# First tile in four loads, its first products ahead of tile 1's transposes, last evictions on two engines: a pairwise-product kernel on one core

## The chip, the cores and the metric

One core of a Trainium2 chip runs the kernel. The metric is the device time of one execution in microseconds. The kernel before takes 153.96 us (median of 3 runs, 153.94 to 154.0). All loads and stores of tiles are issued by SyncE (SP in the rows), the matmuls run on TensorE (PE; its weight loads are shown as PEld), the copies out of PSUM run on VectorE (DVE) and ScalarE (ACT), and GpSimd (POOL) builds an identity matrix and stores the pairs.

## The reference

The input holds 2048 samples of 27 feature vectors with 128 numbers each, in float32. The output row of a sample is its 27 x 128 numbers unchanged, followed by the 351 dot products of its different features:

```python
interactions = jnp.einsum('bfd,bgd->bfg', embeddings, embeddings)
flat_interactions = interactions[:, _TRIU_I, _TRIU_J]      # i < j: 351 pairs
flat_embeddings = embeddings.reshape(B, -1)
return jnp.concatenate([flat_embeddings, flat_interactions], axis=1)
```

So 28.3 MB are read and 31.2 MB written, and the products are many small ones of 27 x 27.

## The kernel before

A tile is 128 samples, 1.77 MB; there are 16 tiles. Eight slots in SBUF hold tiles (`tile_x`). SP loads tiles 0 to 7 (tile 0 in two halves, L117, the others whole, L104), stores each tile unchanged to the front part of its output rows (L113), and loads tile t + 8 into a slot once its store has landed and its transposes are done.

PE treats a tile in three steps.

- Transposes (`transpose_unit`, L157): a feature's 128 samples x 128 numbers are turned, so that the 128 numbers lie on partitions. The 27 features of a tile go in four lots ("units", 7, 7, 7 and 6), which use two PSUM buffers `tr_ps` in turn; each lot is called a fill. DVE and ACT copy each its half of a lot into `xT` (L230), and PE may fill a buffer again when both copies of its last lot are done (`tr_copied`).
- Products (`gram_products`, L179): two samples at a time, 53 x 52 products. A tile has two calls, g = 0 and 1, with 32 matmuls each in the program; the trace shows 64 pairs of a weight load and a matmul for a call. Call g writes `gram_ps[g]`; DVE evicts g = 0 and ACT g = 1, each with one large copy (L239) and then two small ones (L244) into `gram`, and then releases the buffer (`gram_copied`).
- The turn (`turn`, L192): after four tiles, 26 transposes put the products of those tiles back with samples on partitions; DVE and ACT copy from there the pairs i < j into `pairs` (L261), and POOL stores these (L144).

The order on each engine is the order of the code. PE first does tile 0's transposes, four lots. Then a loop runs four passes (two loops, `r` and `p`, written as loops and not unrolled) over the calls of four tiles each: in front of each call stand two lots of transposes of the next tile, in two arms of a branch (one for p = 0, one for p = 1), and in front of call g = 0 of a pass's first tile also the turn of the four tiles before. In the very first pass there is nothing to turn, and a branch jumps over it (L214). The last turn stands behind the loop. Below, call (m, g) is the call g of the pass's tile m.

Of the kernel before, what the change touches and what calls it, by code (L numbers as in the profile page):

```python
# [17 lines left out]
def build(nc, x, out):  # L18
# [19 lines left out]
    fills = units * (SUPER + 1)  # L38

    tr_cut = [(feats * u + units - 1) // units for u in range(units + 1)]  # L40
    half_cut = [0, tr_cut[units // 2], feats]
    turn_cut = [(firsts * u + units - 1) // units for u in range(units + 1)]
    pair_at = [f * firsts - f * (f - 1) // 2 for f in range(feats)]

    with ExitStack() as ctx:  # L45
# [3 lines left out]
        def sem(name):  # L49
            return ctx.enter_context(nc.semaphore(name))  # L50
# [9 lines left out]

        ident_zero = sem("ident_zero")
        consts_ready = sem("consts_ready")
        first_half = [sem(f"first_half{h}") for h in range(2)]
        x_loaded = [sem(f"x_loaded{s}") for s in range(slots)]
        x_stored = [sem(f"x_stored{s}") for s in range(slots)]
        tr_filled = sem("tr_filled")
# [1 line left out]
        gram_filled = sem("gram_filled")  # L68

        gram_copied = [sem(f"gram_copied{s}") for s in range(2)]  # L70
        block_copied = [sem(f"block_copied{n}") for n in range(2)]
        pairs_stored = [sem(f"pairs_stored{s}") for s in range(2)]

# [27 lines left out]
        @block.sync  # L101
        def _(sp):
            def load(t):
                sp.dma_start(tile_x[t % slots][:], rows(x, t)).then_inc(x_loaded[t % slots], 16)  # L104

            def store(t):
                if t == 0:
                    for h in range(2):
                        sp.wait_ge(first_half[h], 16)
                else:  # L110
                    sp.wait_ge(x_loaded[t % slots], 16 * (t // slots) + (0 if t % slots == 0 else 16))
                dst = rows(out, t)[:, 0:flat].rearrange("p (f d) -> p f d", f=feats)
                sp.dma_start(dst, tile_x[t % slots][:]).then_inc(x_stored[t % slots], 16)  # L113

            for h in range(2):
                f0, f1 = half_cut[h], half_cut[h + 1]
                sp.dma_start(tile_x[0][:, f0:f1, :], x[0:P, f0:f1, :]).then_inc(first_half[h], 16)  # L117
            for t in range(1, slots):
                load(t)
            for t0 in range(0, tiles - slots, SUPER):  # L120
                for t in range(t0, t0 + SUPER):
                    store(t)
                for t in range(t0, t0 + SUPER):
                    sp.wait_ge(tr_filled, filled(tr_fill(t, units - 1)))
                    sp.wait_ge(x_stored[t % slots], 16 * (t // slots + 1))
                    load(t + slots)
            for t in range(tiles - slots, tiles):
                store(t)
            for s in range(min(2, supers)):
                sp.wait_ge(pairs_stored[s], 16 * ((supers - s + 1) // 2))  # L130
            for s in range(slots):
                sp.wait_ge(x_stored[s], 16 * ((tiles - s + slots - 1) // slots))
# [14 lines left out]
        def _(pe):  # L147
# [33 lines left out]
                                                two[:, :, 0:firsts], start=True, stop=True)  # L181
                last.then_inc(gram_filled, 1)

            def turn(first_fill, i, s):
                for g in range(gram_units):
                    pe.wait_ge(gram_copied[g], SUPER * s + SUPER + 1)
                for u in range(units):
                    fill = first_fill + u
                    wait_slot_free(fill, i)
                    for f in range(turn_cut[u], turn_cut[u + 1]):  # L190
                        n = f - turn_cut[u]
                        last = nc.tensor.transpose(tr_ps[fill % 2][:, n // 4, n % 4, 0:used], gram[0:used, :, f],  # L192
                                                   ident[0:used, 0:used])
                    last.then_inc(tr_filled, 1)

            pe.wait_ge(consts_ready, 1)
            for u in range(units):
                pe.wait_ge(first_half[u // 2], 16)
                transpose_unit(0, u, u)
            with pe.Fori(0, rounds) as r:  # L200
                with pe.Fori(0, 2) as p:
                    i = r * 2 + p
                    for m in range(SUPER):
                        for g in range(gram_units):
# [8 lines left out]
                            if m == 0 and g == 0:  # L213
# [3 lines left out]
                                        pe.sem_inc(tr_copied[s], 2 * units // 2)  # L217
                                with pe.Else():
                                    turn(units + 2, i, i - 1)
                            gram_products(m, g, i)  # L220
            turn(turn_fill(supers - 1, 0), 0, supers - 1)

        def run_copies(eng, copy, me):
            def copy_transposes(t, u):
                fill = tr_fill(t, u)
                if u == 0 and t >= 2:
# [3 lines left out]
                copy(xT[t % 2][:, :, f0:f1],  # L230
                     tr_ps[fill % 2][:, me, 0:f1 - f0, :].rearrange("p f b -> p b f")).then_inc(tr_copied[fill % 2], 1)

            def copy_blocks(t, u):
                if u != me:
                    return
                eng.wait_ge(gram_filled, gram_units * t + u + 1)
                t0 = (t % SUPER) * groups + u * gram_unit

                copy(gram[0:used, t0:t0 + gram_unit, :],  # L239
                     gram_ps[u][0:used, :, firsts:half_cols]).then_inc(block_copied[me], 1)  # L240
                eng.wait_ge(block_copied[me], t + 1)
                for h in range(GROUP // HALF):
                    p0 = HALF_ROW * h
                    last = copy(gram[p0:p0 + firsts, t0:t0 + gram_unit, :],  # L244
                                gram_ps[u][p0:p0 + firsts, :, 0:firsts])
                last.then_inc(gram_copied[u], 1)
# [54 lines left out]
```

## Time and profile before

| | before |
|---|---|
| median of 3 runs | 153.96 us |
| profiled execution | 154.02 us, span 152.2 us |
| PE busy | 126.0 us (83%) |
| DVE, ACT busy | 73.6 us, 70.3 us |
| hardware DMA queue | 89.3% of 16 engines' span |
| granted TensorE clock, mean | 0.965 |

The span runs from the first to the last instruction of the program that the profile shows, 1.8 us less than the device time. The digits of the page are tenths of a slice of 3.8 us. A row of the timeline joins equal instructions that follow each other; in brackets stands the idle time ahead of the first, and what ended it.

### The profile page before, as it was taken

What the parts mean: (1) busy time and instruction counts of PE and PEld (TensorE: products, weight loads), DVE (VectorE), ACT (ScalarE), POOL (GpSimd) and SP (SyncE); (2) the same over time, 40 slices, a digit from 0 to 9 for tenths busy, and PEclk for the clock granted to TensorE, in tenths of its full rate; (3) what the DMA queues carried; (4) which work ended last, traced back from release to release, by engine and by line L of the source; (5) the groups of instructions that cost most, each with busy time, mean ns of one, the idle gap of its engine ahead of it and who ended that gap; (6) DMA issues with size and microseconds to landing.
All of it is one profiled execution on the core that took longest, in us unless ns stands there. A gap on an engine that the chain in (4) does not pass through costs nothing.

```text
span 152.2 us, 5811 instructions
## 1 busy us (share of the span) xinstructions
PE 126.0 (83%) x2584; PEld 116.3 (76%) x2584; DVE 73.6 (48%) x178; ACT 70.3 (46%) x153; POOL 3.7 (2%) x10
## 2 busy tenths in 40 slices
PE   0569684977499899999998999999998999998620
PEld 0558674966499789999897899999988999988620
DVE  4042724337026367365564664746655656374320
ACT  3053351543163733745666437375565264744410
POOL 1000000000000002000000010000000100000010
PEclk9999999999659999999999999999999999999995
DMA  4999999999999999999999999999999999999313
GB/s 156 443 429 436 422 418 433 429 414 306 425 426 421 415 432 420 420 421 437 421 421 425 425 418 420 427 432 432 429 418 429 418 416 403 419 418 425 151 73 145
DMA packets 5529, 59.62 MB, mean 392 GB/s; under 512 B 592, under 2 KB 592, under 8 KB 1552
## 3 DMA queue, kind: packets, MB, share of 16 engines
q1 hardware_dynamic: 4752, 56.63, 89.3%
q0 software_dynamic: 768, 2.88, 4.9%
q8 instruction: 6, 0.10, 0.3%
q14 instruction: 3, 0.02, 0.0%
HBM read 28.31 MB, written 31.19 MB: 391 GB/s over the span
## 4 chain that ended last, share of the span: by engine, by line
PE 76%; issue 7%; DMA 6%; ACT 4%; DVE 2%; SPq 1%; POOLq 0%; DVEq 0%
PE gram_ps L179 37%; PE tr_ps L157 31%; PE tr_ps L192 7%; DMA tile_x<-in_x_dram 6%; DVE pairs L261 2%; ACT gram L244 2%; ACT gram L239 1%; ACT xT L230 1%; SPq L117 1%; POOLq L45 0%; DVEq L45 0%; DVEq L254 0%; POOLq L89 0%
## 5 line engine op out<-in xcount | busy, mean ns | idle before, releaser
L157 PE MATMUL tr_ps<-ident,tile_x 128*128 128x128 f32 x432 | 57.2, 286 | 10.3 <-DMA tile_x<-in_x_dram 6.9
L179 PE MATMUL gram_ps<-xT 128*53 128x52 f32 x2048 | 58.8, 216 | 6.3 <-issue 6.3
L179 PEld LDWEIGHTS gram_ps<-xT 128*53 128x53 f32 x2048 | 54.4, 131 | 11.8 <-issue 11.5
L157 PEld LDWEIGHTS tr_ps<-ident,tile_x 128*128 128x128 f32 x432 | 49.4, 146 | 12.8 <-issue 11.2
L230 ACT COPY xT<-tr_ps 128x512 f32<-128x512 f32 x64 | 39.4, 639 | 40.0 <-PE tr_ps L157 39.3
L230 DVE COPY xT<-tr_ps 128x384 f32<-128x384 f32 x64 | 34.5, 557 | 40.6 <-PE tr_ps L157 38.3
L239 DVE COPY gram<-gram_ps 117x416 f32<-117x416 f32 x16 | 9.5, 592 | 22.2 <-PE gram_ps L179 22.2
L239 ACT COPY gram<-gram_ps 117x416 f32<-117x416 f32 x16 | 8.1, 505 | 25.5 <-PE gram_ps L179 25.5
L244 DVE COPY gram<-gram_ps 26x416 f32<-26x416 f32 x32 | 18.7, 584 | 0.8
L192 PE MATMUL tr_ps<-ident,gram 117*128 117x117 f32 x104 | 14.0, 285 | 3.0 <-ACT gram L244 1.7
L244 ACT COPY gram<-gram_ps 26x416 f32<-26x416 f32 x32 | 15.9, 496 | 0.7
L192 PEld LDWEIGHTS tr_ps<-ident,gram 117*128 117x128 f32 x104 | 12.6, 207 | 4.5 <-issue 1.8
L261 DVE COPY pairs<-tr_ps 128x104 f32<-128x104 f32 (+7 forms) x64 | 9.1, 210 | 7.7 <-PE tr_ps L192 7.2
L261 ACT COPY pairs<-tr_ps 128x88 f32<-128x88 f32 (+9 forms) x40 | 5.7, 207 | 8.6 <-PE tr_ps L192 8.4
L144 POOL DMA_DIRECT2D out_dram<-pairs x4 | 3.0, 743 | 142.9 <-DVE pairs L261 142.9
L279 DVE MEMSET gram_ps<- 32x1024 f32 x2 | 1.8, 912 | 1.2 <-PEq L295 1.0
L230 ACT ACT_TABLE_LOAD x1 | 1.3, 1283 | 0.7 <-PEq L295 0.7
L138 POOL TENSOR_SCALAR_AFFINE_SELECT ident<-ident 128x128 f32<-128x128 f32 x1 | 0.3, 282 | 0.2 <-POOL ident L136 0.2
L136 POOL MEMSET ident<- 128x128 f32 x1 | 0.2, 204 | 0.3 <-POOLq L295 0.3
L295 POOL MEMSET const-float32-0.0<- 128x1 f32 x1 | 0.1, 98 | 0.2 <-issue 0.2
L295 POOL MEMSET const-bfloat16-1.0<- 128x1 bf16 x1 | 0.1, 101 | 0.0
L295 POOL MEMSET const-uint8-127<- 128x1 uint8 x1 | 0.1, 101 | 0.0
(1 smaller groups left out, 0.1 us busy)
## 6 DMA issues: line engine op xcount, KB each, us to landing
out_dram<-tile_x SPq DMA_DIRECT2D x16, 1728.0 KB, 35.8
tile_x<-in_x_dram SPq DMA_DIRECT2D x15, 1728.0 KB, 18.4
out_dram<-pairs POOLq DMA_DIRECT2D x4, 702.0 KB, 12.2
tile_x<-in_x_dram SPq DMA_DIRECT2D x1, 896.0 KB, 4.6
tile_x<-in_x_dram SPq DMA_DIRECT2D x1, 832.0 KB, 6.2
```

Source lines behind the costliest of these rows:

```text
L117: sp.dma_start(tile_x[0][:, f0:f1, :], x[0:P, f0:f1, :]).then_inc(first_half[h], 16)
L138: nc.gpsimd.affine_select(out=ident[:], in_=ident[:], compare_op=ALU.not_equal, fill=1.0, base=0, pattern=[[-1, P]], channel_multiplier=1) ...
L144: pool.dma_start(dst[:, :, flat:flat + n_pairs], pairs[s % 2][:]).then_inc(pairs_stored[s % 2], 16)
L157: last = nc.tensor.transpose(tr_ps[fill % 2][:, half, f - f0, :], tile_x[slot][:, f, :], ident[:])
L179: last = nc.tensor.matmul(gram_ps[g][HALF_ROW * h:HALF_ROW * h + half_rows, q, 0:half_cols], two.rearrange("p b f -> p (b f)")[:, 1:HALF * ...
L192: last = nc.tensor.transpose(tr_ps[fill % 2][:, n // 4, n % 4, 0:used], gram[0:used, :, f], ident[0:used, 0:used])
L230: copy(xT[t % 2][:, :, f0:f1], tr_ps[fill % 2][:, me, 0:f1 - f0, :].rearrange("p f b -> p b f")).then_inc(tr_copied[fill % 2], 1)
L239: copy(gram[0:used, t0:t0 + gram_unit, :], gram_ps[u][0:used, :, firsts:half_cols]).then_inc(block_copied[me], 1)
L244: last = copy(gram[p0:p0 + firsts, t0:t0 + gram_unit, :], gram_ps[u][p0:p0 + firsts, :, 0:firsts])
L261: last = copy(to[:, :, :, pair_at[f]:pair_at[f] + firsts - f], at[:, :, :, f:firsts])
L279: nc.vector.memset(gram_ps[u][32:HALF_ROW, :, :], 0.0).then_inc(gram_copied[u], 1)
L295: nc = bacc.Bacc("TRN2", target_bir_lowering=False, num_devices=1)
```

## The change

Tile 0 is loaded in four pieces, one for each lot of transposes, with a semaphore each. The first call of products of tile 0 is issued ahead of the loop; the loop's own call (0, 0) moves into the branch that holds the turn, so that the first pass jumps over both. Of the last tile's second call, the two small copies are split: ACT makes the large one and one small one, DVE the other, and the last turn waits for both.

```diff
-            for h in range(2):
-                f0, f1 = half_cut[h], half_cut[h + 1]
-                sp.dma_start(tile_x[0][:, f0:f1, :], x[0:P, f0:f1, :]).then_inc(first_half[h], 16)
+            for u in range(units):
+                f0, f1 = tr_cut[u], tr_cut[u + 1]
+                sp.dma_start(tile_x[0][:, f0:f1, :], x[0:P, f0:f1, :]).then_inc(first_part[u], 16)
...
-            def turn(first_fill, i, s):
+            def turn(first_fill, i, s, last=False):
                 for g in range(gram_units):
-                    pe.wait_ge(gram_copied[g], SUPER * s + SUPER + 1)
+                    if last and g == gram_units - 1:
+                        pe.wait_ge(last_copied, 2)
+                    else:
+                        pe.wait_ge(gram_copied[g], SUPER * s + SUPER + 1)
...
             for u in range(units):
-                pe.wait_ge(first_half[u // 2], 16)
+                pe.wait_ge(first_part[u], 16)
                 transpose_unit(0, u, u)
+            gram_products(0, 0, 0)
             with pe.Fori(0, rounds) as r:
...
                                 with pe.Else():
                                     turn(units + 2, i, i - 1)
-                            gram_products(m, g, i)
-            turn(turn_fill(supers - 1, 0), 0, supers - 1)
+                                    gram_products(m, g, i)
+                            else:
+                                gram_products(m, g, i)
+            turn(turn_fill(supers - 1, 0), 0, supers - 1, last=True)
...
+            def copy_last_blocks(t, u):
+
+                t0 = (t % SUPER) * groups + u * gram_unit
+                if u == me:
+                    eng.wait_ge(gram_filled, gram_units * t + u + 1)
+                    copy(gram[0:used, t0:t0 + gram_unit, :],
+                         gram_ps[u][0:used, :, firsts:half_cols]).then_inc(block_copied[u], 1)
+                eng.wait_ge(block_copied[u], t + 1)
+                p0 = HALF_ROW * me
+                copy(gram[p0:p0 + firsts, t0:t0 + gram_unit, :],
+                     gram_ps[u][p0:p0 + firsts, :, 0:firsts]).then_inc(last_copied, 1)
+
             def copy_blocks(t, u):
+                if t == tiles - 1 and u == gram_units - 1:
+                    copy_last_blocks(t, u)
+                    return
```

On PE at the head of the loop, before: the last lot of tile 0's transposes, three branches of the loops, and the arm of p = 0 with its wait for tile 1.

```order
L157 MATMUL tr_ps<-ident,tile_x 128x128 [waits tr_copied1,first_half1]
L157 MATMUL tr_ps<-ident,tile_x 128x128 x5
L200 UNCONDITIONAL_BRANCH
L201 UNCONDITIONAL_BRANCH
L205 COMPARE_AND_BRANCH
L164 ISA
L150 ISA [waits x_loaded1]
L157 MATMUL tr_ps<-ident,tile_x 128x128 [waits tr_copied0]
```

The same place on PE in the changed kernel:

```order
L157 MATMUL tr_ps<-ident,tile_x 128x128 [waits tr_copied1,first_part3]
L157 MATMUL tr_ps<-ident,tile_x 128x128 x5
L179 MATMUL gram_ps<-xT 53x52 [waits gram_copied0,tr_copied1,tr_copied0]
L179 MATMUL gram_ps<-xT 53x52 x31
L204 UNCONDITIONAL_BRANCH
L205 UNCONDITIONAL_BRANCH
L209 COMPARE_AND_BRANCH
L164 ISA
L150 ISA [waits x_loaded1]
L157 MATMUL tr_ps<-ident,tile_x 128x128 [waits tr_copied0]
```

A call of 32 matmuls now stands between tile 0's last transpose and the loop.

On PE at the end of the turn inside the loop, before: the turn's last transposes (L192), its closing branch (L218, where the first pass lands when it jumps over the turn), and the loop's call (0, 0).

```order
L192 MATMUL tr_ps<-ident,gram 128x117 [waits tr_copied1]
L192 MATMUL tr_ps<-ident,gram 128x117 x5
L218 UNCONDITIONAL_BRANCH
L173 ISA
L174 ISA [waits tr_copied1,tr_copied0]
L179 MATMUL gram_ps<-xT 53x52 [waits gram_copied0]
L179 MATMUL gram_ps<-xT 53x52 x31
L205 COMPARE_AND_BRANCH
L150 REGISTER_ALU
```

The same place on PE in the changed kernel:

```order
L195 MATMUL tr_ps<-ident,gram 128x117 [waits tr_copied1]
L195 MATMUL tr_ps<-ident,gram 128x117 x5
L173 REGISTER_ALU
L174 ISA [waits tr_copied1,tr_copied0]
L179 MATMUL gram_ps<-xT 53x52 [waits gram_copied0]
L179 MATMUL gram_ps<-xT 53x52 x31
L222 UNCONDITIONAL_BRANCH
L209 COMPARE_AND_BRANCH
L150 ISA
L157 MATMUL tr_ps<-ident,tile_x 128x128 [waits tr_copied0]
```

The closing branch (now L222) has moved behind the call, so the jump of the first pass passes over the turn and the call.

## Rows read from the trace of the kernel before

**Rows 1.** The page: busy times, slices, DMA queues

```profile
PE 126.0 (83%) x2584; PEld 116.3 (76%) x2584; DVE 73.6 (48%) x178; ACT 70.3 (46%) x153; POOL 3.7 (2%) x10
...
DMA  4999999999999999999999999999999999999313
GB/s 156 443 429 436 422 418 433 429 414 306 425 426 421 415 432 420 420 421 437 421 421 425 425 418 420 427 432 432 429 418 429 418 416 403 419 418 425 151 73 145
...
q8 instruction: 6, 0.10, 0.3%
```

**Rows 2.** Timeline of PE, 4 to 56 us: start, duration, work, idle before

```profile
5.48 4.80 PE L157 MATMUL tr_ps<-ident,tile_x 128*128 128x128 f32 x27 [5.48 <-DMA tile_x<-in_x_dram]
11.71 1.74 PE L157 MATMUL tr_ps<-ident,tile_x 128*128 128x128 f32 x14 [1.43 <-DMA tile_x<-in_x_dram]
13.38 1.78 PE L179 MATMUL gram_ps<-xT 128*53 128x52 f32 x64
...
19.66 0.89 PE L179 MATMUL gram_ps<-xT 128*53 128x52 f32 x26 [1.80 <-issue]
...
26.52 1.14 PE L157 MATMUL tr_ps<-ident,tile_x 128*128 128x128 f32 x9 [2.00 <-issue]
...
32.51 1.58 PE L179 MATMUL gram_ps<-xT 128*53 128x52 f32 x55 [1.08 <-issue]
...
40.13 1.15 PE L179 MATMUL gram_ps<-xT 128*53 128x52 f32 x19 [3.21 <-issue]
...
48.33 1.78 PE L179 MATMUL gram_ps<-xT 128*53 128x52 f32 x64
```

**Rows 3.** DMA queues: q8 in 17.2:18.3 and in 50.9:52.1

```profile
q8 instruction: 1, 0.02, 5.6%
...
q8 instruction: 1, 0.02, 5.8%
```

**Rows 4.** Timeline 136:153, then DMA of 110:111, 144.6:149 and 146:152.2

```profile
136.74 3.44 PE L179 MATMUL gram_ps<-xT 128*53 128x52 f32 x128 [0.18 <-issue]
...
139.19 1.18 DVE L244 COPY gram<-gram_ps 26x416 f32<-26x416 f32 x2
140.23 0.51 ACT L239 COPY gram<-gram_ps 117x416 f32<-117x416 f32 x1 [2.09 <-PE gram_ps L179]
140.77 1.00 ACT L244 COPY gram<-gram_ps 26x416 f32<-26x416 f32 x2
...
141.87 1.72 PE L192 MATMUL tr_ps<-ident,gram 117*128 117x117 f32 x13 [1.69 <-ACT gram L244]
...
146.60 0.71 POOL L144 DMA_DIRECT2D out_dram<-pairs  x1 [26.65 <-DVE pairs L261]
...
out_dram<-tile_x SPq DMA_DIRECT2D x1, 1728.0 KB, 39.4
...
q1 hardware_dynamic: 9, 0.11, 6.1%
...
GB/s 89 0 0 0 89 0 0 89 0 0 0 89 326 353 415 353 380 361 353 380 326 408 353 326 263 64 27 0 27 27 27 27 18 0 0 0 0 0 0 0
...
out_dram<-pairs POOLq DMA_DIRECT2D x1, 702.0 KB, 5.2
```

**Rows 5.** Timeline 0:26, SP and the first copies; landing of tile 0's halves

```profile
0.74 0.86 SPq L117 DMA_DIRECT2D tile_x<-in_x_dram  x2
...
8.62 0.56 DVE L230 COPY xT<-tr_ps 128x384 f32<-128x384 f32 x1 [0.81 <-PE tr_ps L157]
...
tile_x<-in_x_dram SPq DMA_DIRECT2D x1, 896.0 KB, 4.6
tile_x<-in_x_dram SPq DMA_DIRECT2D x1, 832.0 KB, 6.2
```

**Rows 6.** Busy time by stretch: DVE, ACT, POOL behind PE, then clock

```profile
40.10:46.00 5.90, 5.87 (x71) 5.44 (x73) 1.12 (x2) 2.83 (x5) 0.00 (x0) 0.51 1.02 429
...
50.10:140.20 90.10, 87.54 (x1913) 81.15 (x1911) 51.39 (x128) 49.11 (x110) 2.26 (x3) 1.00 1.01 422
```

More of the change, by code:

```diff
@@ L40, in build @@
     tr_cut = [(feats * u + units - 1) // units for u in range(units + 1)]
-    half_cut = [0, tr_cut[units // 2], feats]
     turn_cut = [(firsts * u + units - 1) // units for u in range(units + 1)]
@@ L62, in build @@
         consts_ready = sem("consts_ready")
-        first_half = [sem(f"first_half{h}") for h in range(2)]
+        first_part = [sem(f"first_part{u}") for u in range(units)]
         x_loaded = [sem(f"x_loaded{s}") for s in range(slots)]
@@ L70, in build @@
         gram_copied = [sem(f"gram_copied{s}") for s in range(2)]
+        last_copied = sem("last_copied")
         block_copied = [sem(f"block_copied{n}") for n in range(2)]
@@ L107, in store @@
                 if t == 0:
-                    for h in range(2):
-                        sp.wait_ge(first_half[h], 16)
+                    for u in range(units):
+                        sp.wait_ge(first_part[u], 16)
                 else:
@@ L113, in store @@
                 sp.dma_start(dst, tile_x[t % slots][:]).then_inc(x_stored[t % slots], 16)
-            for h in range(2):
-                f0, f1 = half_cut[h], half_cut[h + 1]
-                sp.dma_start(tile_x[0][:, f0:f1, :], x[0:P, f0:f1, :]).then_inc(first_half[h], 16)
+            for u in range(units):
+                f0, f1 = tr_cut[u], tr_cut[u + 1]
+                sp.dma_start(tile_x[0][:, f0:f1, :], x[0:P, f0:f1, :]).then_inc(first_part[u], 16)
             for t in range(1, slots):
```

## The prediction

> **What bounds the kernel now.** I read the page first, then the timeline of PE, the last 16 us, and the DMA queues by stretch. The page [rows 1] shows two things near their limit: PE is busy 83% of 152.2 us and the 16 DMA engines' digits stand at 9 in all slices from 2 to 37. A third row looks like nothing: queue q8, "instruction", six packets, 0.10 MB, so 16 KB each.
>
> PE's timeline of the first pass through its loop [rows 2] explains that third row. PE stops in the middle of runs of equal work, with 26 pairs of a call of 64 still to do, with 9 of 13 transposes, with 55 pairs, with 19 pairs, for 1.80, 2.00, 1.08 and 3.21 us, and each time the releaser is "issue": nothing that the program waits for. Each stop ends shortly behind a q8 packet (the first of the six lies in 17.2 to 18.3, the sixth in 50.9 to 52.1 [rows 3]). I read this as PE's instructions arriving in 16 KB pieces. Counting slots in the order confirms it: a transpose is two rows of the trace (weight load and matmul), each of the 32 matmuls that the order prints for a call runs as two such pairs, so a call is 128 slots, and each branch, register instruction or separate wait is one. From the first stop to the second lie 53 (rest of the call and its branch) + 31 (the arm with 14 transposes) + 30 (the other arm, jumped over) + 132 (the next call with its control) + 10 = 256 slots; the next two gaps also count to 256. So code that is jumped over counts too. Six packets in all means that passes 2 to 4 fetch nothing: the loop stays on chip after pass 1.
>
> The price of one such page: PE restarts at 19.66, 26.52, 32.51 and 40.13 [rows 2], so 6.86, 5.99 and 7.62 us a page, although the work in a page is only some 4.5 to 5 us. The packets say the same: from the first at 17.2 to the sixth at 50.9 are five steps of 6.74. A piece is thus asked for when the one before it is entered, and it takes that long because the DMA engines are full [rows 1]. Pass 1 is bound by this chain until 40.13; its last call starts at 48.33 and ends at 50.11. From there PE is busy for 87.54 of 90.10 us [rows 6], up to the last products at 140.18 [rows 4].
>
> The end has two strands [rows 4]. PE's strand: last products, ACT's three copies from 140.23 to 141.77, the turn, the copies of pairs, the store issued at 146.60, landed 5.2 later at 151.8. The DMA strand: the last store of a tile, issued at 110.5, lands 39.4 later, at 149.9. In 144.6 to 149.0 the hardware queue has 6.1% of 16 engines, so one engine alone is still at it; from 146 on, the pairs' packets run on nearly all engines until about 150.0, then the rate falls to 27 GB/s, one engine, until about 151.1. That engine first finishes its tile and then its share of the pairs. So PE's strand has about 1.1 us of slack: later by less than that costs nothing, and earlier gains nothing, since the late engine has no idle time to give.
>
> **The change part by part.** The sum is made against the profiled execution, 154.02 us with a span of 152.2 (the median of the runs is 153.96).
>
> Four pieces. The halves landed at 5.3 and 7.4 (0.74 + 4.6, 1.18 + 6.2 [rows 5]), 2.0 us a half, so the first quarter lands about 1 us sooner, at 4.3. Two more issues at 0.43 each on SP move tile 1's issue from 1.6 (0.74 + 0.86) to 2.5, in front of a queue that is busy with tile 0 until 7.4: hidden. What more and smaller packets cost the full queue no row shows: between 0 and those 0.9; I take 0, as the queue stays fed. SP's store of tile 0 waits for four landings instead of two, the last as late as before.
>
> First products ahead. The transposes of tile 0 start near 4.4. All 27 took 4.80 us with their waits [rows 2], so they end near 9.2, or near 9.7 where a slower start of PE takes more of them. The last copy of 0.56 [rows 5] makes it 9.9 to 10.3, and the call of 1.7 us fills what was a wait for tile 1 (10.28 to 11.71) and ends at about 11.8. So far PE is some 1.6 us ahead. Nothing is queued behind the new wait that could run: it is the copies of tile 0 that the loop waited for as well.
>
> Now the pages. Before, a page begins two pairs into call (0,0), at 13.4, and the next one arrived 6.3 later, at 19.66. In the changed program, 129 slots more stand ahead of the loop, so that same page begins at the loop's first arm, and it is entered as soon as the call is issued, near 11.6. That next page is due at 11.6 + 6.3 = 17.9, 1.8 sooner. But in the page just entered stand the turn and the second copy of call (0,0), which pass 1 jumps over: 31 + 30 + 5 + 187 + 3 = 256 slots, of which 14 transposes run. PE has used it up at 13.5 and stands still for over 4 us. From there to the end of pass 1 the loop needs five more pages, where before it needed four: the loop's end moves from inside the page that came fifth to 34 slots into the one that came sixth. Each has 4.2 to 5.1 us of work, below the 6.0 to 7.6 that the next one takes, so the chain is bound by arrivals all through. With the five steps of before, 33.7 in all, the last arrives at 17.9 + 33.7 = 51.6; its 17 pairs take 0.45: pass 1 ends at 52.05 instead of 50.11, **1.9 us later**. Bounds: with five times 5.99 it ends at 48.3 (1.8 sooner), with five times 7.62 at 56.5 (6.4 later). I take the mean because the queue is as full as before. The granted clock adds a risk: behind the stop of 3.21 us, in which PE did nothing, it was 0.51 from 40.1 to 46.0 [rows 6], the lower level of 1.2 GHz: 19 pairs took 1.15 us there, 26 pairs 0.89 at 19.66 [rows 2]. The longer stop at 13.5 may do this again; it slows work that mostly waits for the next page anyway, so I add nothing (at most 2.9: 5.9 us at 0.51 instead of 1).
>
> The Trainium skill ("Runtime: NRT & Kernel Launch", section "Instruction fetch mechanics") says that instructions come in blocks of 16 KiB, 256 each, the next fetched while the current one runs, and that the cost of crossing a block is mostly hidden. The block size agrees with the trace; the hiding does not, with stops of 1.08 to 3.21 us in pass 1. By the page's rule the 1.9 later would be about 1.6 sooner.
>
> Last evictions. ACT's second small copy (0.50) goes to DVE, free since 140.37, at 0.59 [rows 4], beside ACT's first. The turn is released near 141.43 instead of 141.77: **0.35 sooner**; bounds 0 and 0.5. DVE's next work, the pairs, comes after the turn anyway.
>
> Sum: 1.9 - 0.35 = 1.55 us later at the store of pairs; passes 2 to 4 have no slack for it, since PE has hardly a wait there that a delay could fill [rows 6]. Of it, 1.1 vanish behind the late DMA engine: **+0.5, so 154.5 us**.
>
> **The rivals.**
> Rival A, hidden: the steps are shorter, below 6.55 on the mean, and PE's strand is less than 1.1 later, or even earlier. Then the late DMA engine alone sets the end: 154.0 to 154.2. For it: one step of 5.99, and the 7.62 step fell in a slice with 306 GB/s [rows 1], a disturbance that need not hit again. Against: five steps in a row averaged 6.74.
> Rival B, faster: the stops do not follow the pages as counted, PE keeps its 1.6 and 0.35, and the engine that ends last does so for a reason that moves with PE's strand. The gain is then up to 1.95: 152.1; with the one engine's lag only partly gone about 153.3. Against it: the late engine is still in tiles' stores until 149.0, and these wait for loads and not for PE.
> Rival C, far slower: the loop now begins in one page and ends in the eighth from it. If entering that one drives out the loop's first page, each of three returns fetches again: 3 x 6.74 = 20.2, so 174. It decides as soon as a ninth page exists behind the loop; six q8 packets in all before show only that eight were held.
>
> **How the numbers follow.** Forecast 0.49, A 0.33, B 0.12, C 0.06. Within 0.2% of before (0.31 us, about what a measurement can tell) is A; faster is B; slower is the forecast with C. Range: low end 153.8 (B's upper part and all of A), high end 156.3, which is steps of 7.1 on the mean (17.9 + 35.5 + 0.45 = 53.85, 3.7 later, less 0.35 and 1.1). The forecast's own range is 154.3 to 156.3.
>
> **What would show it.** In the changed kernel's profile: first transpose near 4.4; the first call before tile 1's transposes, ending near 11.8; then 14 transposes and a stop of about 4 us released by "issue"; a q8 packet near 15.5; restarts 6 to 7.6 apart with five of them after the first; the end of pass 1 near 52; a turn that starts about 1.3 us after the last products instead of 1.7; a store of pairs issued near 148; still one DMA engine alone near 149. Wrong would be: no stop after the 14 transposes (the slot count is off), steps clearly under 6 us, or pairs landing earlier than 151.5.

## The result: 23.8 us slower

The changed kernel takes 177.71 us (median of six runs, 177.13 to 179.1) against 153.95 for the kernel before on the same chip: a ratio of 1.157, 95% interval 1.151 to 1.162. The forecast was 154.5 with a range to 156.3. The mechanism of rival C came true, but at one of three returns, and that one cost 23 us where rival C priced three at 20.2. In the times below, one run of the padded kernel before (180.91) and one of the early call alone (182.60, the one that was profiled) are left out as slow, over 1.5% above the fastest run of their kernel.

The profiled execution took 179.10 us, with a span of 177.3: 25.1 more than the 152.2 of before. It is the longest of the six runs, so the stretches below add up to 25.1 and not to the 23.8 of the medians. The page of the changed kernel, with the rows that answer to [rows 1]:

```profile
span 177.3 us, 5816 instructions
...
PE 130.9 (74%) x2584; PEld 120.9 (68%) x2584; DVE 74.3 (42%) x179; ACT 69.8 (39%) x152; POOL 3.7 (2%) x10
...
PE   0971799839558999999100999859968699999770
...
PEclk9999579999999999999965589996999999999997
...
DMA  5999999999999999999999999999999714000004
...
q8 instruction: 16, 0.26, 0.6%
```

The work is the same, 2584 matmuls; q8 has 16 packets instead of six. PE's digits have a hole in slices 20 to 22 (4.43 us each, so about 84 to 98), and the DMA engines have next to nothing to do from slice 33 on, some 35 us ahead of the end: PE is now so late that the transfers no longer bound anything.

The stages show where the 25.1 us lie. Busy time by stretch in the changed kernel; the columns are the stretch, its length, then PE, PEld, DVE, ACT and POOL with instructions, the granted clock, the DMA share and GB/s; the last two rows are two short stretches spoken of below:

```profile
0.00:53.70 53.70, 35.32 (x647) 32.30 (x647) 19.77 (x34) 18.11 (x30) 0.69 (x6) 0.94 0.98 400
53.70:84.70 31.00, 30.25 (x646) 28.02 (x646) 17.93 (x44) 17.21 (x38) 0.84 (x1) 1.00 1.01 424
84.70:138.90 54.20, 34.82 (x646) 32.29 (x646) 17.98 (x44) 17.29 (x39) 0.71 (x1) 0.84 1.01 418
138.90:166.90 28.00, 27.02 (x619) 25.11 (x619) 15.61 (x40) 14.76 (x34) 0.71 (x1) 1.00 0.16 64
166.90:177.30 10.40, 3.47 (x26) 3.13 (x26) 3.02 (x18) 2.42 (x12) 0.71 (x1) 0.89 0.19 70
...
97.94:104.40 6.46, 6.46 (x35) 6.38 (x35) 2.52 (x10) 2.14 (x7) 0.00 (x0) 0.59 1.01 424
...
18.80:24.80 6.00, 5.96 (x78) 5.53 (x77) 1.13 (x2) 1.21 (x2) 0.00 (x0) 0.50 1.03 436
```

The kernel before, cut at the same places:

```profile
0.00:50.10 50.10, 35.02 (x647) 32.02 (x647) 19.77 (x34) 18.25 (x30) 0.69 (x6) 0.93 0.97 397
50.10:81.10 31.00, 30.25 (x648) 28.02 (x646) 17.91 (x44) 17.15 (x38) 0.84 (x1) 1.00 1.01 424
81.10:112.20 31.10, 30.26 (x647) 28.02 (x646) 17.90 (x44) 17.26 (x38) 0.71 (x1) 1.00 1.01 425
112.20:140.20 28.00, 27.02 (x619) 25.11 (x619) 15.58 (x40) 14.70 (x34) 0.71 (x1) 1.00 1.01 418
140.20:152.20 12.00, 3.48 (x26) 3.14 (x26) 2.44 (x17) 2.91 (x13) 0.71 (x1) 0.84 0.36 140
```

Row by row: pass 1 with the start is 3.6 longer, pass 2 equal, pass 3 is 23.1 longer (54.2 against 31.1), pass 4 equal, the end 1.6 shorter; the sum is 25.1. Nearly all of it is in one pass of four, and passes 2 and 4 run the same code at the old speed.

PE's timeline of the changed kernel shows pass 1 (it answers to [rows 2]), then the start of pass 3 (start, duration, work, idle before with its releaser):

```profile
4.42 4.92 PE L157 MATMUL tr_ps<-ident,tile_x 128*128 128x128 f32 x27 [4.42 <-DMA tile_x<-in_x_dram]
10.03 1.78 PE L179 MATMUL gram_ps<-xT 128*53 128x52 f32 x64 [0.70 <-issue]
12.33 1.74 PE L157 MATMUL tr_ps<-ident,tile_x 128*128 128x128 f32 x14 [0.52 <-DMA tile_x<-in_x_dram]
18.84 2.93 PE L157 MATMUL tr_ps<-ident,tile_x 128*128 128x128 f32 x13 [4.77 <-issue]
...
31.80 0.80 PE L179 MATMUL gram_ps<-xT 128*53 128x52 f32 x24 [0.90 <-issue]
...
53.05 0.65 PE L179 MATMUL gram_ps<-xT 128*53 128x52 f32 x17 [1.89 <-issue]
...
97.94 3.25 PE L157 MATMUL tr_ps<-ident,tile_x 128*128 128x128 f32 x14 [13.24 <-issue]
...
119.44 0.80 PE L179 MATMUL gram_ps<-xT 128*53 128x52 f32 x24 [2.15 <-issue]
```

Between the last products of pass 2 and the first transposes of pass 3 PE stands still for 13.24 us, released by "issue"; at the same return the kernel before waited 0.61. Then pass 3 shows three of the stops that pass 1 had, at the same places: with 24 pairs of a call left (31.80 and 119.44), with 53 (46.78 and 132.22), with 17 (53.05 and 138.21). The stop of 3.07 at 39.98 in pass 1 does not come back, and there is one more, 0.76 at 112.92 with 60 left. The four are 0.76 + 2.15 + 1.56 + 1.62 = 6.1 us. PE's busy time in pass 3 is 34.82 instead of 30.26: 4.6 more for equal work, because of the clock behind the stops (granted 0.59 from 97.94 to 104.40, so mostly the lower level of 1.2 GHz, behind 13.24 us without a matmul; 0.71 from 119.4 to 125.2, behind the stop of 2.15). With 13.24 - 0.61 these make 23.3, against 23.1 found.

The branch that leads back and the code queue name the cause. Of the outer loop's branch, line 204 in the changed kernel (shortest, median and longest time in ns, first and last start in us), the trace has two; the long one is that of 84.4:

```profile
L204 PEldq COMPARE_BRANCH  x2: 76/3616/7155, 84.4 to 166.6; - x2
```

The same branch in the kernel before, its line 200:

```profile
L200 PEldq COMPARE_BRANCH  x2: 76/142/209, 80.8 to 139.9; - x2
```

DMA queues of the changed kernel in 53.5 to 86, in 86 to 89 and in 86 to 137 (packets, MB, share of 16 engines):

```profile
q1 hardware_dynamic: 1059, 13.02, 95.0%
q0 software_dynamic: 192, 0.72, 5.6%
q14 instruction: 2, 0.02, 0.1%
...
q8 instruction: 2, 0.03, 6.0%
...
q8 instruction: 9, 0.15, 1.3%
```

Pass 2 fetches nothing up to 86. The branch back then takes 7.155 us (0.209 at most before), and nine packets of 16 KB follow up to 137: with the six of pass 1 and one at 166.7, at the end of the program, sixteen. Counted in the order, the changed loop begins 4 slots ahead of the end of one 16 KB page and ends 36 slots into the eighth from it; before, it lay in seven pages (from slot 123 of the first to slot 162 of the seventh).

The reading that the experiments below test: PE's sequencer, on which the branches above lie, holds eight pages and drops the oldest for a new one. At the end of pass 2 it asked for the page behind the loop, a ninth, and this took the place of the loop's first page. That one had to be fetched at the return; it took the place of the second, which was needed next, and so on through all eight. With the page behind the loop these are nine packets. The last of the eight takes the place of the ninth page, so from then on the whole loop is held again, and the return to pass 4 waits for nothing. The return to pass 3 waits for two pages, since the loop's head has only four slots in its first: 7.155 us for the branch, the rest for the page behind it. The chain from page to page is argued from the nine packets. A return that gives up all held pages at once when it misses the first would fetch the same nine, and so would a rule that drops the page longest unused; no run separates these. Common to all is that the ninth page takes the place of the loop's first, and that the whole loop is fetched again.

The end of the changed kernel, which answers to [rows 4], timeline of 166 to 177.3:

```profile
166.92 0.51 ACT L244 COPY gram<-gram_ps 117x416 f32<-117x416 f32 x1 [2.09 <-PE gram_ps L179]
167.45 0.50 ACT L248 COPY gram<-gram_ps 26x416 f32<-26x416 f32 x1
167.45 0.58 DVE L248 COPY gram<-gram_ps 26x416 f32<-26x416 f32 x1 [0.40 <-ACT gram L244]
...
168.13 1.72 PE L195 MATMUL tr_ps<-ident,gram 117*128 117x117 f32 x13 [1.26 <-DVE gram L248]
...
172.86 0.71 POOL L144 DMA_DIRECT2D out_dram<-pairs  x1 [26.22 <-DVE pairs L282]
```

The split copies run side by side and the turn starts 1.26 after the products instead of 1.69. The store of pairs finds the DMA engines idle and lands 4.0 after its issue, not 5.2.

### The profile page after: what moved, and what is told of

Read it like the earlier page. It is cut to its first block, busy times and chain, and to the rows that moved or that the text cites. A ratio compares the mean times of both kernels' runs of the same rounds, so it can differ in the third digit from the quotient of the medians.

```text
span 177.3 us, 5816 instructions
## 1 busy us (share of the span) xinstructions
PE 130.9 (74%) x2584; PEld 120.9 (68%) x2584; DVE 74.3 (42%) x179; ACT 69.8 (39%) x152; POOL 3.7 (2%) x10
## 4 chain that ended last, share of the span: by engine, by line
PE 67%; issue 19%; DMA 5%; ACT 3%; DVE 2%; SPq 1%; POOLq 0%; DVEq 0%
PE gram_ps L179 32%; PE tr_ps L157 28%; PE tr_ps L195 7%; DMA tile_x<-in_x_dram 5%; DVE pairs L282 2%; ACT gram L265 1%; SPq L117 1%; ACT xT L236 1%; ACT gram L260 1%; POOLq L44 0%; DVE gram L248 0%; ACT gram L244 0%; DVEq L44 0%; DVEq L275 0%; POOLq L89 0%
## 5 line engine op out<-in xcount | busy, mean ns | idle before, releaser
L157 PE MATMUL tr_ps<-ident,tile_x 128*128 128x128 f32 x432 | 60.1, 295 | 26.9 <-issue 21.9
L157 PEld LDWEIGHTS tr_ps<-ident,tile_x 128*128 128x128 f32 x432 | 52.0, 151 | 29.4 <-issue 27.6
L179 PE MATMUL gram_ps<-xT 128*53 128x52 f32 x2048 | 60.0, 217 | 11.9 <-issue 11.9
L179 PEld LDWEIGHTS gram_ps<-xT 128*53 128x53 f32 x2048 | 55.3, 132 | 18.0 <-issue 16.8
L265 DVE COPY gram<-gram_ps 26x416 f32<-26x416 f32 x32 | 18.7, 584 | 0.8
L195 PE MATMUL tr_ps<-ident,gram 117*128 117x117 f32 x104 | 14.7, 299 | 2.2 <-DVE gram L248 1.3
L195 PEld LDWEIGHTS tr_ps<-ident,gram 117*128 117x128 f32 x104 | 13.6, 210 | 3.4 <-issue 1.4
L265 ACT COPY gram<-gram_ps 26x416 f32<-26x416 f32 x30 | 14.9, 496 | 0.7
L248 DVE COPY gram<-gram_ps 26x416 f32<-26x416 f32 x1 | 0.6, 579 | 0.4 <-ACT gram L244 0.4
L248 ACT COPY gram<-gram_ps 26x416 f32<-26x416 f32 x1 | 0.5, 496 | 0.0
```

Source lines behind the costliest of these rows:

```text
L157: last = nc.tensor.transpose(tr_ps[fill % 2][:, half, f - f0, :], tile_x[slot][:, f, :], ident[:])
L179: last = nc.tensor.matmul(gram_ps[g][HALF_ROW * h:HALF_ROW * h + half_rows, q, 0:half_cols], two.rearrange("p b f -> p (b f)")[:, 1:HALF * ...
L248: copy(gram[p0:p0 + firsts, t0:t0 + gram_unit, :], gram_ps[u][p0:p0 + firsts, :, 0:firsts]).then_inc(last_copied, 1)
L265: last = copy(gram[p0:p0 + firsts, t0:t0 + gram_unit, :], gram_ps[u][p0:p0 + firsts, :, 0:firsts])
```

## The experiments

**Theory:** the pages as just told. **Main rival:** the outer loop's way back, or another effect of the early call, costs the time, and the count of pages is a coincidence. In several kernels a block of transposes is placed in a branch whose condition is never met; it is jumped over and runs no work, but takes slots.

**The loop's head moved on by 13 slots.** All of the change is kept; ahead of the loop:

```diff
             gram_products(0, 0, 0)
+            with pe.Fori(0, 2) as z:
+                with pe.If(z == 2):
+                    for _ in range(4):
+                        nc.tensor.transpose(tr_ps[0][:, 0, 0, :], tile_x[0][:, 0, :], ident[:])
             with pe.Fori(0, rounds) as r:
```

> The changed kernel with a small loop ahead of the main loop that holds an arm of 4 transposes that is never taken: 13 slots more ahead of the loop, the work unchanged. The main loop's head moves from 4 slots before the end of its 16 KB page to 9 slots into the next page; its end stays in the page that comes seventh from there. Theory (the first page is driven out by the page behind the loop, once that is asked for in pass 2, and pages then drive each other out in turn): no page is asked for twice, q8 shows 7 packets up to the last pass, the two returns of the outer loop cost under 1 us, pass 1 still ends 3 to 4 us later than before, time 154.5 to 157. Rival (the outer branch itself costs the 7.2 us and the refetch, however the pages lie, because the loop's code is longer): 177 to 179, with 15 or 16 packets.

Measured: 154.19, ratio 1.0023 (0.9992 to 1.0054). It has seven packets on q8. PE's timeline at the end of pass 1 and at the return to pass 3:

```profile
49.02 0.80 PE L179 MATMUL gram_ps<-xT 128*53 128x52 f32 x24 [1.44 <-issue]
50.14 1.74 PE L157 MATMUL tr_ps<-ident,tile_x 128*128 128x128 f32 x14 [0.32 <-issue]
...
81.42 1.74 PE L157 MATMUL tr_ps<-ident,tile_x 128*128 128x128 f32 x14 [0.62 <-issue]
```

Thirteen slots more, with every instruction of the change still there, take away all of the loss: the loop now begins in the next page and spans seven. The page behind the loop was fetched here too, the seventh packet, at 82.92, but by the reading above what it replaced was the page ahead of the loop, and the return waits 0.62 (before: 0.61). The rival falls: the outer branch and the early call are still there, and cost nothing. A miss: the time was expected at 154.5 to 157, with pass 1 3 to 4 us later than before; pass 1 ended at 49.8. The first call ended at 12.8 and the next pages came earlier, with steps of 5.7 to 6.7 us.

**The kernel before, with its loop moved onto eight pages.** No part of the change, only 60 transposes jumped over, 125 slots:

```diff
                 transpose_unit(0, u, u)
+            with pe.Fori(0, 2) as z:
+                with pe.If(z == 2):
+                    for _ in range(60):
+                        nc.tensor.transpose(tr_ps[0][:, 0, 0, :], tile_x[0][:, 0, :], ident[:])
             with pe.Fori(0, rounds) as r:
```

> The kernel before, with nothing of the change, but with 125 slots (an arm of 60 transposes that is never taken, in a loop of its own) ahead of the main loop, so that the outer loop's head lies 8 slots before the end of its 16 KB page and the loop ends 31 slots into the page that comes seventh behind it. No engine does other work. Theory: the refetch of the changed kernel appears, 15 or 16 packets on q8, a branch of some 7 us at the outer return, time 174 to 179. Rival (the early call, its place or its waits cost the time): within 2 us of the kernel before.

Measured: 177.9 (three runs, 177.34 to 178.34), ratio 1.1547 (1.1491 to 1.1603), with 16 packets. PE's timeline at the return to pass 3, whose head now lies 8 slots ahead of a page's end:

```profile
90.94 0.47 PE L157 MATMUL tr_ps<-ident,tile_x 128*128 128x128 f32 x1 [7.36 <-issue]
95.91 3.03 PE L157 MATMUL tr_ps<-ident,tile_x 128*128 128x128 f32 x13 [4.50 <-issue]
```

One wait for the loop's first page, one transpose that stands in it, one wait for the second: the two pages of the return, seen apart. No engine does other work than before, and the loss is the same. This shows the cause: where the loop's code lies in the pages, and not what the change does.

**The parts alone.** One kernel has the pieces and the split copies without the early call; the other has only the early call. The first, against the changed kernel:

```diff
             for u in range(units):
                 pe.wait_ge(first_part[u], 16)
                 transpose_unit(0, u, u)
-            gram_products(0, 0, 0)
             with pe.Fori(0, rounds) as r:
...
                                 with pe.Else():
                                     turn(units + 2, i, i - 1)
-                                    gram_products(m, g, i)
-                            else:
-                                gram_products(m, g, i)
+                            gram_products(m, g, i)
```

> Only two of the three parts: tile 0 in four pieces and the last evictions split; the first call stays in the loop. Slots as in the kernel before. Theory: no refetch, 6 packets on q8. The turn starts 0.35 to 0.45 us sooner behind the last products; the DMA engine that ends last takes most of it: 153.4 to 154.1. Rival (the four pieces disturb the queue): over 154.5.

> Only the third part: the first call ahead of the loop, tile 0 in halves, evictions as before. Loop head and end lie in the pages as in the changed kernel. Theory: all of the loss is here, 176.5 to 179, with 15 or 16 packets on q8. Rival (the loss needs the four pieces or the shared eviction as well): under 160.

Measured: without the early call 153.82, ratio 0.9987 (0.9971 to 1.0002), six packets; the early call alone 180.81 (three runs, 179.34 to 180.84), ratio 1.1709 (1.1649 to 1.1768), 16 packets and a return that waits 12.94. The whole loss belongs to the early call; it came 1.8 above the upper end of what was expected, and what these 1.8 are no run shows. The other kernel shows what the two parts are worth here, first in the timeline of its end:

```profile
140.27 1.72 PE L195 MATMUL tr_ps<-ident,gram 117*128 117x117 f32 x13 [1.26 <-DVE gram L245]
...
144.99 0.71 POOL L144 DMA_DIRECT2D out_dram<-pairs  x1 [26.25 <-DVE pairs L279]
```

and in the DMA of 146 to 152, GB/s in 40 slices:

```profile
GB/s 0 176 309 393 337 401 393 337 429 337 337 457 337 309 253 149 0 0 28 0 28 28 28 28 28 0 28 28 28 28 0 19 0 0 0 0 0 0 0 0
```

The store of pairs is issued 1.6 sooner than in [rows 4]: 0.43 by the split copies, most of the rest because pass 1 ended at 48.83 instead of 50.11, its pages coming sooner in this run. That the four pieces bring this about is not shown. Nearly all engines are done after 16 of the 40 slices, at about 148.4. One engine goes on at 28 GB/s to the 32nd, about 150.7, and the last landing is at 151.31. So 1.6 us on PE's strand gain nothing that can be measured: the late engine sets the end, as the prediction read it.

**A longer stay in the last page.** In the changed kernel pass 1 made no request for the ninth page, though it too ended in the eighth. With 50 transposes jumped over ahead of the loop, it ends 141 slots into its last page and stays there longer:

```diff
             gram_products(0, 0, 0)
+            with pe.Fori(0, 2) as z:
+                with pe.If(z == 2):
+                    for _ in range(50):
+                        nc.tensor.transpose(tr_ps[0][:, 0, 0, :], tile_x[0][:, 0, :], ident[:])
             with pe.Fori(0, rounds) as r:
```

> The changed kernel with an arm of 50 transposes that is never taken ahead of the main loop: the loop begins 101 slots into its page and ends 141 slots into the page that comes sixth behind it, so pass 1 spends a whole call, over 1.7 us, in that last page. The loop's first page is not the program's first, so nothing that the loop needs is driven out. Question: does the page behind the loop get asked for in pass 1, when the last page has only just arrived, or in pass 2? Theory 1 (a request is dropped when the loop jumps back soon after it): the seventh q8 packet starts 3.5 to 6 us behind the arrival of the last page in pass 1, near 55 to 60. Theory 2 (on entering a page that was itself waited for and is left by a jump back, nothing is asked for): it starts in pass 2, at 80 or later, as in the run with the head moved. Time 153.5 to 156 in either case, 7 packets.

Measured: 155.93 (two runs, 154.92 and 156.93), ratio 1.0134 (1.0082 to 1.0186). PE's timeline at the end of pass 1, then the DMA of 53 to 56:

```profile
50.44 1.78 PE L179 MATMUL gram_ps<-xT 128*53 128x52 f32 x64 [1.85 <-issue]
52.59 1.74 PE L157 MATMUL tr_ps<-ident,tile_x 128*128 128x128 f32 x14 [0.36 <-issue]
...
q8 instruction: 1, 0.02, 2.1%
```

The last page arrived at 50.44 and was left some 1.8 us later, and a seventh packet followed at 53.62, 1.4 behind the end of pass 1 and sooner than the 55 to 60 expected; nothing was fetched after it. So the page behind is asked for when the last one is held that long, and was not in the changed kernel's pass 1 (17 pairs, 0.65 us) nor in that of the first experiment (24 pairs, 0.80 us). In the run of 154.92 the loss of 1.1 us is that of pass 1, which ended at 52.2: the store of pairs went out at 148.40 (146.60 in [rows 4]) and landed at 152.7, beyond what the late engine hides. The run of 156.93 has no trace.

**A loop that is longer itself.** If theory and count hold, a loop that has a long stay in its eighth page must lose its pages at all three returns. The same 50 transposes, jumped over, at the head of the loop's body:

```diff
                     i = r * 2 + p
+                    with pe.If(p == 2):
+                        for _ in range(50):
+                            nc.tensor.transpose(tr_ps[0][:, 0, 0, :], tile_x[0][:, 0, :], ident[:])
                     for m in range(SUPER):
```

> The changed kernel with an arm of 50 transposes that is never taken at the head of the main loop's body, so that the loop's head stays 4 slots before the end of its page and its end lies 137 slots into the last page: pass 1 spends a whole call (1.7 us) in that page instead of 17 pairs. Theory (the page behind the loop is asked for whenever the last page is held long enough, and it takes the place of the loop's first page): now it is asked for in pass 1 too and again in passes 2 and 3, so all three returns find the first page gone and each costs some 22 us (7 for the branch, 6 for the next page, the stops behind it): 154 + 66 = 220, range 205 to 232, and near 32 packets on q8. Rival (only the outer loop's branch, r, can lose the page, and only once): 175 to 183, 16 packets.

Measured: 202.33 (201.34 and 203.32), ratio 1.3159 (1.3005 to 1.3313), some 3 us below the low end, with 34 packets on q8: six in pass 1, nine at each of three returns, one at the end. PE's first work in passes 2, 3 and 4:

```profile
64.61 1.75 PE L157 MATMUL tr_ps<-ident,tile_x 128*128 128x128 f32 x7 [13.30 <-issue]
...
118.02 2.39 PE L157 MATMUL tr_ps<-ident,tile_x 128*128 128x128 f32 x10 [12.39 <-issue]
...
160.70 3.25 PE L157 MATMUL tr_ps<-ident,tile_x 128*128 128x128 f32 x14 [6.54 <-issue]
```

All three returns lose the loop, the inner loop's as well as the outer's, which leaves no room for the rival that only the outer branch does it. The last return waits half as long. Busy time around the second and the last, columns as above, shows why:

```profile
108.00:118.00 10.00, 0.00 (x0) 0.00 (x0) 0.00 (x0) 0.00 (x0) 0.00 (x0) 0.63 1.00 418
...
150.00:161.00 11.00, 4.46 (x115) 4.11 (x111) 2.79 (x5) 3.03 (x6) 0.00 (x0) 0.88 0.02 6
```

At the second the DMA engines are full (1.00), at the last empty (0.02): the four packets of 150 to 161 start 3.0 us apart, half the time of a page or less, and the total falls below what was expected.

**An early call that fits.** If the page count is all that is wrong, the change should be had for nothing. Here the early call is the loop's own, to which pass 1 jumps; tile 1's first 14 transposes stand behind it a second time, some 100 slots less than a second call. The loop still ends in its seventh page. Against the kernel without the early call, where next_transposes holds the lines that choose the transposes:

```diff
                             if m == 0 and g == 0:
                                 with pe.If(i == 0):
-                                    for s in range(2):
-                                        pe.sem_inc(tr_copied[s], 2 * units // 2)
+                                    pe.wait_ge(consts_ready, 1)
                                 with pe.Else():
+                                    next_transposes()
                                     turn(units + 2, i, i - 1)
-                            gram_products(m, g, i)
+                                gram_products(m, g, i)
+                                with pe.If(i == 0):
+                                    transpose_next(1, 0, 0, r, i)
+                                    for s in range(2):
+                                        pe.sem_inc(tr_copied[s], 2 * units // 2)
+                            else:
+                                next_transposes()
+                                gram_products(m, g, i)
```

> All three parts of the change, but the early call without a second copy: in the first pass a branch jumps over tile 1's first transposes and the turn to the loop's own call (0, 0), and tile 1's first 14 transposes stand a second time behind the call for the first pass. The loop grows by some 30 slots instead of 130 with the copy ahead, and stays inside the pages that it had. Theory: 6 packets on q8, the first earlier than before (the page boundary is met when the call is issued near 10), pass 1 ends 3 to 5 us sooner than before; the store of pairs is issued 3 to 6 us sooner, but the DMA engine that ends last holds the end: 153.2 to 154.0. Rival (PE's strand sets the end): 149 to 151.

Measured: 153.77, ratio 0.999 (0.9974 to 1.0006), with six packets. Pass 1 ended some 1.4 sooner than before, not 3 to 5, since its pages still came 6.2 to 6.6 apart and bound it; the store of pairs went out at 145.39, 1.2 sooner and not 3 to 6, and landed 6.2 later, at 151.6, 0.2 before where it did. It is the best form of the change and no faster than the kernel before.

**The slack at the end.** In the kernel before, GpSimd fills an unused tile ahead of the last store of pairs:

```diff
                     wait_fill_copied(pool, turn_fill(s, u))
+                if s == supers - 1:
+                    nc.gpsimd.memset(idle[:], 0.0).then_inc(ident_zero, 1)
+                    pool.wait_ge(ident_zero, 2)
```

> The kernel before with one more memset (128x512, some 0.8 to 1.0 us with its wait) on GpSimd just ahead of the store of the last pairs; nothing else. Theory (the last DMA engine gives the end, PE's strand has about 1.1 us of slack): at most 0.2 us longer, 153.8 to 154.2. Rival (the store of the pairs sets the end): 0.8 to 1.0 us longer, 154.7 to 155.

Measured: 153.92, ratio 1.0002 (0.9993 to 1.0011). Timeline of its end:

```profile
146.46 0.53 POOL L145 MEMSET idle<- 128x512 f32 x1 [27.26 <-DVE pairs L265]
147.28 0.71 POOL L148 DMA_DIRECT2D out_dram<-pairs  x1 [0.30 <-POOL idle L145]
```

The store went out 0.7 later than in [rows 4] and landed after 4.4 instead of 5.2: the end did not move. Of the 1.1 us of slack that the prediction claimed, 0.7 are shown.

**Whose is the late engine?** Two kernels take the pairs off GpSimd's queue, on the ground of the kernel without the early call: in one, ACT issues all four stores of pairs (its added lines are shown); in the other, SP issues the last.

```diff
+                if me == 1:
+                    for u in (units - 2, units - 1):
+                        wait_fill_copied(eng, turn_fill(s, u))
+                    dst = out[bass.ds(s * P * SUPER, P * SUPER)].rearrange("(t b) n -> t b n", b=GROUP)
+                    eng.dma_start(dst[:, :, flat:flat + n_pairs], pairs[s % 2][:]).then_inc(pairs_stored[s % 2], 16)
```

> Four pieces and split last evictions (the run with no early call), and the four stores of pairs issued by ACT's hardware queue instead of GpSimd, each behind ACT's last copy of the turn. Theory (one DMA engine falls behind in the stores of pairs of GpSimd's software queue, and its lag is what PE's strand cannot beat): without that queue the last tile's store lands 2 us or more sooner, the pairs land some 4 us behind their issue near 145, time 151 to 153. Rival (the late engine is slow in tiles' stores whatever queue the pairs take): the last tile's store again near 149.5, time 153.4 to 154.

> The same, but only the last store of pairs leaves GpSimd, for SP's queue, in which all tiles' stores stand before it. Theory: on the late engine its share then follows the tile's packets as it did before, so at most 0.5 us is gained: 153.2 to 153.9. Rival (issue and start on GpSimd's queue are what costs at the end): over 0.7 us sooner, under 153.1.

Measured: 153.84, ratio 0.9991 (0.9977 to 1.0004), and 153.82, ratio 0.9998 (0.9984 to 1.0013). DMA of 144 to 152 in the kernel with the pairs on ACT's queue:

```profile
GB/s 0 69 0 0 69 0 0 69 0 69 0 0 69 0 218 406 330 434 337 337 406 358 406 330 85 14 28 21 21 21 21 28 21 21 21 7 0 0 0 0
...
q10 hardware_dynamic: 528, 0.72, 24.6%
q1 hardware_dynamic: 11, 0.12, 3.7%
```

In the first slices, of 40, one engine still works through packets of tiles (q1, 11 of them), alone until the pairs start at 146.8 and alone again from 149 to 151. The last store of a tile lands at 149.94, as before. Fifteen of its sixteen parts landed by 144.4. The theory that GpSimd's queue makes this engine late falls: the lag is there without any packet of that queue. With the last store on SP's queue the end does not move either, as was expected of it (at most 0.5 us). What makes it stays open; in the changed kernel it ends long before the pairs and costs nothing.

## Why the prediction was wrong

**The step that failed** is the sentence "Six packets in all means that passes 2 to 4 fetch nothing: the loop stays on chip after pass 1". It held for the loop before, which lies in seven pages, and was carried over to a loop that lies in eight. The prediction counted that eighth page itself, and used it only for one more arrival in pass 1. In the sum passes 2 to 4 add nothing; measured, the return to pass 3 and the fetches behind it add 23.1 us.

**Rival C** named the mechanism, its place and its condition ("as soon as a ninth page exists behind the loop"), and got a chance of 0.06. The condition was settled by the count and not uncertain: there is code behind the loop, so the ninth page exists. What was uncertain was how many pages are held. The eight that the prediction names are the six fetched and the two that by the slot count were there at the start; of these the passes used the loop's seven again, and that an eighth was still there no row showed. So the rows left open whether a loop of eight pages with code behind it would stay, and a chance of 0.06 was too small for an open question. Its price was wrong in both factors: not three returns of one page each, 3 x 6.74, but one return, where two pages cost 13.24 at once and all eight are fetched again, 23.1 in all. That its 174 lies near the 177.7 is luck: the two errors balance.

**Pass 1** was forecast 1.9 later and came 3.6 later. The slot count held: the stop came behind the 14 transposes and lasted 4.77 ("over 4 us"), five steps led from the first arrival to the last, and 17 pairs stood behind it. The sizes: the first page came at 18.84 and not 17.9, the five steps took 34.2 instead of 33.7, the 17 pairs 0.65 instead of 0.45; that makes the 1.65 by which the pass ended behind the 52.05 of the forecast. The clock behind the 4.77 us stop, named as a risk, did fall: 0.50, so 1.2 GHz, from 18.8 to 24.8. The two pages from there took 13.0 together, no more than others, as the next page was what PE waited for. One bound of rival A does not follow from the prediction's own sum: PE's strand is 1.1 later at steps of 6.64 (17.9 + 5 x 6.64 + 0.45 is 51.55, 1.44 later, less 0.35), not at 6.55.

**The start** went as forecast: transposes at 4.42, the first call from 10.03 to 11.8. **The last evictions** gave 0.43 where 0.35 stood. **The late DMA engine** was read rightly and is shown by the kernels of the parts, the compact call and the late store: between 1.6 sooner and 0.7 later on PE's strand, the end stays within half a us. Where all three parts were there and no page was fetched again, the times were 153.77 and 154.19: about rival A's 154.0 to 154.2.

The Trainium skill ("Runtime: NRT & Kernel Launch", section "Instruction fetch mechanics") says that instructions are held in a first-in, first-out memory, 128 KiB for PE, filled in blocks of 16 KiB. The runs agree with the size: 128 KiB are eight such blocks, and the loop of eight blocks loses its first to the ninth; the prediction used this section for the block size alone. The same section says, working from 32 KiB, that the memory is two lines and that a taken branch out of the two pages at hand forces a fetch; for PE the trace of before speaks against that, with branches back over seven pages of 0.209 us (outer loop) and 0.228 us (inner loop) at most and six packets in all.

## What to carry to other kernels

Count a loop's instruction slots, with the code that it jumps over and the control, from the page in which it begins, before adding code to it or ahead of it: here seven pages of 256 slots are free after the first pass, and with an eighth each pass that asks for the page behind the loop is followed by a fetch of the whole loop, 23 us in this kernel. A few slots of padding ahead of the loop can be the whole difference (13 of them took 177.7 back to 154.2). And where an engine's strand ends in a store, see first which DMA engine ends last: 1.6 us gained on PE were worth nothing here.

## What the runs showed of the hardware that was not expected

- A loop over eight code pages is not refetched at each return. In the changed kernel one of three returns lost its pages; with a longer stay in the last page all three did (34 packets, 202.33 us). Pass 1 of the changed kernel left its last page after 0.65 us of pairs and asked for nothing; a stay of 1.8 us asked for the next page. Why the stay of 17 pairs at the end of pass 2 did ask is not settled. That pass leaves by the outer loop's branch. It also differs in that the page was held already: in passes 1 and 3 the sequencer had to wait for it, and the branch back then started 0.18 us behind the page's first weight load (53.04 and 53.22 in pass 1), with 9 of the 17 pairs' weight loads still to run. No run separates the two.
- One page too many costs the whole loop and not one page: nine packets in pass 3, with a return of 13.24 us and 6.1 us of later stops.
- A page's price depends on the other transfers: the branch back took 7.155 us with the DMA engines full, and the whole return of the longer loop waited 6.54 us when those were idle, against 13.30 and 12.39 at its other two.
- One of the 16 DMA engines ends its share of the tiles' stores later than the rest, with the last tile landed at 149.9 and at 149.94, whether the pairs go by GpSimd's queue or by ACT's.
